# Preparing the first two blocks and the projection's weights inside the constants phase

### Which function is being tuned?

```python
def _layernorm(x, axis=-1, eps=1e-05):
    m = jnp.mean(x, axis=axis, keepdims=True)
    v = jnp.var(x, axis=axis, keepdims=True)
    return (x - m) / jnp.sqrt(v + eps)
...
x = x + attn_a(_layernorm(x), W_q, W_k, W_v, W_o, b_o)    # 16 heads, causal softmax
x = x + ffn(_layernorm(x), W_exp, ..., down_bias)         # butterfly, gelu, butterfly
x = x + attn_b(_layernorm(x), time_decay, ...)
x = x + ffn(_layernorm(x), W_exp, ..., down_bias)
# in attn_a:
    q = (x @ W_q).reshape(b, s, H, HD).transpose(0, 2, 1, 3)
    k = (x @ W_k).reshape(b, s, H, HD).transpose(0, 2, 1, 3)
    v = (x @ W_v).reshape(b, s, H, HD).transpose(0, 2, 1, 3)
```

### What does the change do?

The statistics, inverse deviation and normalisation of blocks 0 and 1, and the split of the weights, are done by the engines' programs of the constants phase. The semaphores and buffers that these need become shared by the two phases, and `chosen`, `other` and `exp_rows` move to the start of their region so that the weight halves can take their place once they are read. Later blocks are prepared as before, by the same functions under other names.

```diff
 # consts_phase
-        shelf = Shelf(nc, k.map.late, k.map.project_inputs)
+        shelf = Shelf(nc, k.map.late, k.map.project_early)
+        chosen = sb("chosen", [P, HT, P])
+        other = sb("other", [P, HT, P])
+        exp_rows = sb("exp_rows", [P, CT, HID])
...
 # its GpSimd program
             pool.wait_ge(made, 3)
+            for j in range(2):
+                k.inverse_std_of_input(pool, 0, j)
 # its VectorE program
-            def high_stages(which, x, stages, base):
+            def high_stages(which, x, stages, base, between=lambda m: None):
...
+                    between(m)
                     dve.wait_ge(high_done, base + (m + 1) * PAIRS * 2)
...
             low_paths(0)
             low_paths(1)
+            for j in range(2):
+                k.statistics_of_input(dve, 0, j)
+            for c in range(CT):
+                dve.wait_ge(k.w_high, c + 1)
+                dve.tensor_tensor(k.w_half[1][:, c], k.w_raw[:, c], k.w_half[0][:, c], ALU.subtract).then_inc(k.w_low, 1)
             dve.wait_ge(small_loaded, 4 * 16)
-            high_stages(0, up_x, range(LOW, STAGES), HIGH_OPS)
+            high_stages(0, up_x, range(LOW, STAGES), HIGH_OPS, lambda m: m < 2 and k.norm_of_input(dve, 0, m))
 # its ScalarE program, behind the copies of w_r and wo_turned
+            act.wait_ge(k.w_loaded, 3 * 16)
+            for c in range(CT):
+                act.activation(k.w_half[0][:, c], k.w_raw[:, c], ACT.Copy).then_inc(k.w_high, 1)
             act.wait_ge(composed, 1)
...
 # project_phase: GpSimd
-            inverse_std(0, 0)
-            inverse_std(0, 1)
 # VectorE
-            for j in range(2):
-                statistics(0, j)
-                norm(0, j)
-            for c in range(CT):
-                dve.wait_ge(w_high, c + 1)
-                dve.tensor_tensor(w_half[1][:, c], w_raw[:, c], w_half[0][:, c], ALU.subtract).then_inc(w_low, 1)
             low_half_of_turned(0, 0)
 # ScalarE
-            act.wait_ge(w_loaded, 3 * 16)
-            for c in range(CT):
-                act.activation(w_half[0][:, c], w_raw[:, c], ACT.Copy).then_inc(w_high, 1)
             turn(0, 0)
...
 # memory_map and shared_tensors
+    m.project_early = m.project_inputs - 8 * 1024 - 320
+    inputs = Shelf(nc, k.map.project_early, k.map.project_inputs)
+    k.xn_in = inputs("a_xn", [P, 2, TT, D])
...
+    k.w_half = [Shelf(nc, at, at + 6 * 1024)(f"w_half{i}", [P, CT, 3 * D], F32R)
+                for i, at in enumerate((k.map.late + 8 * 1024, k.map.late))]
+    def statistics_of_input(dve, b, j):
+        t = b * BPS + j
+        z = j % 2
+        wait(dve, k.a_x_loaded[z], 16 * (b * (BPS // 2) + j // 2 + 1))
+        for a in range(TT):
+            dve.bn_stats(stats[:, z, a], k.x_early[:, z, a]).then_inc(k.in_stat_step, 1)
+        wait(dve, k.in_stat_step, TT * (t + 1))
+        wait(dve, k.in_rstd_done, t - 1)
+        apart(dve)
+        for a in range(TT):
+            dve.bn_aggr(mean_var[:, z, a], stats[:, z, a]).then_inc(k.in_stats_done, 1)
+    def inverse_std_of_input(pool, b, j):
...
+        wait(pool, k.in_stats_done, TT * (t + 1))
+        apart(pool)
+        pool.tensor_scalar(var_eps[:, z], mean_var[:, z, :, 1], EPS, None, ALU.add).then_inc(k.in_eps_added, 1)
+        wait(pool, k.in_eps_added, t + 1)
+        pool.tensor_tensor(rstd[:, z], var_eps[:, z], k.minus_half[:], ALU.pow).then_inc(k.in_rstd_done, 1)
+    def norm_of_input(dve, b, j):
...
+        wait(dve, k.in_stats_done, TT * (t + 1))
+        wait(dve, k.in_rstd_done, t + 1)
+        wait(dve, k.in_turned, t - 1)
+        for a in range(TT):
+            dve.tensor_scalar(k.xn_in[:, z, a], k.x_early[:, z, a], mean_var[:, z, a, 0:1], rstd[:, z, a:a + 1],
+                              ALU.subtract, ALU.mult).then_inc(k.xn_in_done, 1)
```

More of the change, by code:

```diff
@@ L221, in consts_phase @@
         high_w = sb("high_weights", [P, 2, HIGH, HT // 2, 4])
-        chosen = sb("chosen", [P, HT, P])
-        other = sb("other", [P, HT, P])
         paths = sb("paths", [P, 2, HT, 2 * (P - 1)])
@@ L226, in consts_phase @@
         low_down = sb("low_down", [P, HID])
-        exp_rows = sb("exp_rows", [P, CT, HID])
         exp_cols = sb("exp_cols", [P, HT, D + 1])
@@ L525, in project_phase @@
     with ExitStack() as ctx:
-        sb = Shelf(nc, k.map.late, k.map.project_inputs)
+        sb = Shelf(nc, k.map.late + 16 * 1024, k.map.project_early)
         sem = lambda n: ctx.enter_context(nc.semaphore(n))
[L528 to L534, removed]
+        x_in, w_half, xn = k.x_early, k.w_half, k.xn_in
         xt = [sb(f"a_xt{i}", [P, 2, CT, BLK], F32R) for i in range(2)]
@@ L541, in project_phase @@
         ones_made = sem("a_ones_made")
[L542 to L547, removed]
+        xn_done, turned, w_low = k.xn_in_done, k.in_turned, k.w_low
         xt_done = sem("a_xt_done")
         xt_low = sem("a_xt_low")
-        w_high = sem("a_w_high")
-        w_low = sem("a_w_low")
         qk_done = sem("a_qk_done")
@@ L651, in body @@
                 if not (b == BATCH - 1 and j >= BPS - 2):
-                    inverse_std(b, j + 2) if j + 2 < BPS else inverse_std(b + 1, j + 2 - BPS)
+                    k.inverse_std_of_input(pool, *((b, j + 2) if j + 2 < BPS else (b + 1, j + 2 - BPS)))
                 if (b, j) == (0, 1):
@@ L658, in _ @@
         def _(dve):
[L659 to L679, removed]
             def second_part(b, j, lo, hi):
@@ L713, in body @@
                 if ahead:
-                    statistics(*ahead)
+                    k.statistics_of_input(dve, *ahead)
                 second_part(b, j, 0, CT)
                 if ahead:
-                    norm(*ahead)
+                    k.norm_of_input(dve, *ahead)
                 second_part(b, j, CT, 2 * CT)
@@ L1696, in shared_tensors @@
     k.w_raw = inputs("w_raw", [P, CT, 3 * D])
+    inputs = Shelf(nc, k.map.project_early, k.map.project_inputs)
+    k.xn_in = inputs("a_xn", [P, 2, TT, D])
+    stats = inputs("a_stats", [P, 2, TT, 6])
+    mean_var = inputs("a_mean_var", [P, 2, TT, 2])
+    var_eps = inputs("a_var_eps", [P, 2, TT])
+    rstd = inputs("a_rstd", [P, 2, TT])
+    k.w_half = [Shelf(nc, at, at + 6 * 1024)(f"w_half{i}", [P, CT, 3 * D], F32R)
+                for i, at in enumerate((k.map.late + 8 * 1024, k.map.late))]
     masks = Shelf(nc, k.map.masks, k.map.end)
@@ L1713, in shared_tensors @@
                              *[x[:, four] for x in k.down_half]))
+    def statistics_of_input(dve, b, j):
[10 more added lines that the diff above has]
+    def inverse_std_of_input(pool, b, j):
+        t = b * BPS + j
+        z = j % 2
+        wait(pool, k.in_stats_done, TT * (t + 1))
[4 more added lines that the diff above has]
+    def norm_of_input(dve, b, j):
+        t = b * BPS + j
+        z = j % 2
+        wait(dve, k.in_stats_done, TT * (t + 1))
[4 more added lines that the diff above has]
+                              ALU.subtract, ALU.mult).then_inc(k.xn_in_done, 1)
+    k.statistics_of_input, k.inverse_std_of_input = statistics_of_input, inverse_std_of_input
+    k.norm_of_input = norm_of_input
     def load_sums(sp, t):
@@ L1760, in shared_semaphores @@
     k.x_second = sem("x_second")
+    k.in_stat_step = sem("a_stat_step")
+    k.in_stats_done = sem("a_stats_done")
+    k.in_eps_added = sem("a_eps_added")
+    k.in_rstd_done = sem("a_rstd_done")
+    k.xn_in_done = sem("a_xn_done")
+    k.in_turned = sem("a_turned")
+    k.w_high = sem("a_w_high")
+    k.w_low = sem("a_w_low")
     k.parts_stored = [sem(f"a_stored{i}") for i in range(2)]
```

### Where does the old version spend its time?

How to read it: one execution, slowest core, us unless ns; L and a number is a source line. 1 busy time by engine, 2 the same in 40 slices (tenths; PEclk the granted TensorE clock), 3 DMA queues, 4 the chain that set the end, 5 groups by cost and what they waited for, 6 DMA issues and landing times. The chain is left out here.

```text
span 2746.8 us, 49597 instructions
## 1 busy us (share of the span) xinstructions
PE 2555.5 (93%) x18484; PEld 1595.1 (58%) x18484; DVE 2095.8 (76%) x3086; ACT 1704.2 (62%) x3167; POOL 561.1 (20%) x1208
## 2 busy tenths in 40 slices
PE   3798899999999999999999999769999999999999
PEld 2686334443344334433443343369999998888888
DVE  6667899999999999999999998054545576777674
ACT  4342477777777777777777777634443444555443
POOL 0111111211121112111211121134233212111111
PEclk7898699999999999999999999989999999999999
DMA  6595311331133213321332130321101000000000
GB/s 146 184 295 182 55 39 32 60 64 36 34 60 64 39 32 60 64 36 34 60 64 38 32 60 26 127 99 40 46 32 47 16 1 16 24 16 16 16 16 24
DMA packets 116445, 160.39 MB, mean 58 GB/s; under 512 B 42156, under 2 KB 75695, under 8 KB 110063
## 3 DMA queue, kind: packets, MB, share of 16 engines
q1 hardware_dynamic: 102750, 152.73, 22.4%
q10 hardware_dynamic: 13456, 4.50, 0.8%
HBM read 94.14 MB, written 61.34 MB: 57 GB/s over the span
## 5 line engine op out<-in xcount | busy, mean ns | idle before, releaser
L1046 ACT ACTIVATE prob<-p_score 128x512 f32<-128x512 f32 x2176 | 1132.5, 605 | 366.4 <-PE p_score L1070 366.1
L998 DVE TENSOR_REDUCE part_max<-p_peak 128x2 f32<-128x1024 f32 x896 | 1060.9, 1216 | 82.3 <-PE p_peak L1103 76.4
L1070 PE MATMUL p_score<-q_op,k_op 50*128 50x512 f32 (+3 forms) x2560 | 868.5, 417 | 58.8 <-DVE part_max L998 16.7
L1103 PE MATMUL p_peak<-k_op,q_op 48*128 48x512 f32 (+3 forms) x2560 | 873.3, 437 | 13.1 <-DVE part_max L998 10.4
L1070 PEld LDWEIGHTS p_score<-q_op,k_op 50*128 50x128 f32 x2560 | 406.2, 186 | 583.7 <-DVE part_max L998 323.3
L1126 PE MATMUL p_out<-prob,v_op 128*32 128x512 f32 (+3 forms) x5120 | 588.4, 541 | 0.0
L1103 PEld LDWEIGHTS p_peak<-k_op,q_op 48*128 48x128 f32 x2560 | 402.6, 190 | 28.9 <-DVE part_max L998 24.1
L1637 PE MATMUL d_y<-down_half,d_hidden 128*128 128x256 f32 x3072 | 382.2, 284 | 2.6 <-DVE d_hidden L1413 2.6
L1625 PE MATMUL d_h<-d_x_t,up_half 128*128 128x512 f32 x1536 | 370.5, 398 | 11.7 <-DVE d_x_t L1408 5.9
L1637 PEld LDWEIGHTS d_y<-down_half,d_hidden 128*128 128x128 f32 x3072 | 371.3, 190 | 4.0 <-DVE d_hidden L1413 3.1
L1625 PEld LDWEIGHTS d_h<-d_x_t,up_half 128*128 128x128 f32 x1536 | 285.8, 188 | 85.0 <-ACT d_gelu L1532 12.3
(11 more groups left out here) (125 smaller groups left out, 2196.7 us busy)
## 6 DMA issues: line engine op xcount, KB each, us to landing
q_op<-q_parts SPq DMA_DIRECT2D x96, 256.0 KB, 6.9
k_op<-k_parts SPq DMA_DIRECT2D x96, 256.0 KB, 7.1
q_parts<-a_parts SPq DMA_DIRECT2D x32, 512.0 KB, 3.9
k_parts<-a_parts SPq DMA_DIRECT2D x32, 512.0 KB, 6.0
ctx<-o_t SPq DMA_DIRECT2D x64, 256.0 KB, 2.4
x_early<-in_L_attn_a_x SPq DMA_DIRECT2D x16, 512.0 KB, 6.2
num<-ctx SPq DMA_DIRECT2D x64, 128.0 KB
inv_rows<-inv SPq DMA_DIRECT2D x64, 128.0 KB
```

What stands on the lines that cost most here:

```text
L998: dve.tensor_reduce(part_max[:, g, 2 * p:2 * p + 2, at], tile, AX.X, ALU.max)\
L1046: act.activation(prob[:, i % ST.PBUF, par, :], p_s[:, ST.place(z, s, par)], ACT.Exp, scale=SCALE)\
L1070: return pe.matmul(out[:, at:at + n], k_op[z][half(par, ROWS), p, kb * P:(kb + 1) * P], q_op[z][half(par, ROWS), p, q0:q0 + n], start=True ...
L1103: return pe.matmul(bank[:, at:at + n], q_op[y][half(par, PROD), p, q0:q0 + P], k_op[y][half(par, PROD), p, key:key + n], start=start, stop ...
```

### What were the times without the change?

| what | value |
|---|---|
| median of three runs | 2746.65 us (2743.05 to 2747.66) |
| the profiled execution, its own time | 2748.51 us |
| its span in the profile | 2746.8 us |
| TensorE busy | 2555.5 us (93%) |
| VectorE busy | 2095.8 us (76%) |
| ScalarE busy | 1704.2 us (62%) |
| GpSimd busy | 561.1 us (20%) |

### What was expected?

Nothing was taken to be at full rate at the change: the projection waits for its first input. 14.3 us off, less 2.5, 1.2 and 0.4 us, nets 10.2 us: 2736.5 us predicted, 80% range 2731.5 to 2743.

### Faster or slower?

Change in run time: -0.4%.

| | before | changed |
|---|---|---|
| median, six runs each | 2746.01 us (2743.05 to 2747.78) | 2734.55 us (2732.19 to 2736.5) |
| span of the profiled execution | 2746.8 us | 2733.5 us |

The ratio is 0.996 with a 95% interval of 0.995 to 0.997: 11.5 us less at the medians, against 10.2 us forecast. The two profiled spans lie further apart (13.3 us), but they are one execution each, and the runs of one kernel spread over 4 to 5 us.

What follows compares the result with a forecast made beforehand.

Steps and rivals of the forecast that it cites:

- Taken off before the transposes, 10.65 us: Start of the projection: 10.65 us from VectorE's statistics (70.66) to TensorE's first transposes (81.31) go, including 7.33 us waiting for GpSimd.
- Taken off between the first transposes and the first product, 3.6 us: In the projection: about 5.8 us of transpositions, copy and subtractions remain where 9.4 us stood, 3.6 us less.
- The up stages, the last work of VectorE in the constants, 2.5 us later: Constants: 5.7 us of added statistics and low weights, against 3.17 us of VectorE idling, start the stages 2.5 us later.
- Each normalisation between these stages costs 0.6 us: Constants: each 1.38 us normalisation partly fills a pause of about 0.8 us, costing about 0.6 us, so 1.2 us.
- The first instruction may add 0.4 us: Program start may add 0.4 us to the time.
- Net 10.2 us: Whole kernel: 14.3 us taken off, less 2.5, 1.2 and 0.4 us put on, leaves 10.2 us gained.
- The gain survives to the end: After the change's place: TensorE is busy 20.00 of 20 us, nothing tied to absolute time, so the gain should survive.
- The rival: GpSimd's 7.33 us wait reappears between up stages, TensorE equally late after the barrier: 2751 us; no chance of its own given.

### Why was the prediction right, and what carried it?

In the old kernel's trace the first product came 20.1 us after the projection began, and in the changed kernel's 5.6 us after, while the constants grew by only 2.3 us in these two traces. Of these 14.5 us, 7.8 us were waits for GpSimd: they went when its inverse deviation of the two blocks was left out of the old kernel and VectorE did two additions in its place (2736.2 us against 2744.5 us). And 5.6 us of the 7.8 us went when one unused addition behind GpSimd's partition broadcasts drew the change back to ordinary code into the constants (2740.9 against 2745.3 us). With only the inverse deviation and the normalisation put back into the projection, the changed kernel took 2743.4 us, which can't be told apart from the old one's 2744.5 us. The other 6.7 us are VectorE's own work on the two blocks and the weights; this is read from the traces and was not tried by itself.

Point by point:

- *Taken off before the transposes, 10.65 us.* Right: the transposes were the first thing that the projection did, at 73.00 us. The prediction took VectorE's wait of 7.33 us for GpSimd's answer and did not ask what it was. It is the same sum, but the mechanism was missing: 5.6 us of the wait were the change of code. The change also moved that into the constants, where GpSimd was idle for 16.3 us while the statistics were awaited; in the kernel with one addition it took 9.6 us. That it fell into such a gap was luck as far as the prediction goes; GpSimd's answer there came 0.2 us after the statistics.
- *Taken off between the first transposes and the first product, 3.6 us.* Right: 3.8 us (9.43 to 5.63 us). The prediction did not name the second block's own wait for GpSimd, 1.62 us of what went.
- *The up stages, the last work of VectorE in the constants, 2.5 us later.* This is the term that was mis-sized: they began at 55.22 instead of 53.84 us, 1.4 us later. The added work was as priced (5.3 us from 49.93 to 55.22 us, against 5.7), but VectorE came to it 0.7 us sooner than in the old kernel's trace, as its last loads of butterfly weights kept it waiting less. Nothing in the change touches these loads. Against the two other traces of kernels with the old constants, with GpSimd's part of the projection left out and with the one addition, the stages began 1.7 and 1.9 us later.
- *Each normalisation between these stages costs 0.6 us.* 0.4 us each: the last transposes of the constants, which follow the stages, came 2.23 us later; less the 1.38 us of the stages' start, 0.85 us are left for the two.
- *The first instruction may add 0.4 us.* 0.1 us: from the start of those transposes to the start of the projection it took 5.42 us before and 5.53 us after. In those two other traces it took 3.90 us, as TensorE did the transposes in 1.97 instead of 3.57 us at a higher granted clock (1.00 against 0.54 for the kernel without GpSimd's part and the old one).
- *Net 10.2 us.* By the traces 10.65 + 3.8 - 2.23 - 0.1 = 12.1 us at the first product, 11.75 us at the start of the attention. The first product itself gave 0.9 us back: it took 7.43 us instead of 6.55 us, with a granted clock of 0.75 against 0.87 over its time. What was put on depends on the pair of traces: the old kernel's projection began at 70.66 us, but at 68.79 us with GpSimd's part left out and at 68.61 us with the one addition, though VectorE and TensorE had the same work up to there. Against these two the constants grew by 4.2 and 4.4 us, where 4.1 us were forecast, and 10.2 and 10.1 us are left.
- *The gain survives to the end, as TensorE is busy without a pause afterwards.* Right: 11.5 us in the medians. That the 11.75 us of two single traces at the start of the attention lie so near to them is partly chance.
- *The rival: the GpSimd wait reappears between the up stages, and TensorE's first instructions behind the barrier are late by as much.* Neither came. GpSimd had both inverse deviations ready by 56.2 us, and the first normalisation ran at 58.40 us without a wait. TensorE started 0.8 us after ScalarE's last copy of the constants (72.20 to 73.00 us), as the first engine did in the old kernel (69.86 to 70.63 us).

The forecast of 2736.5 us missed the median by 2 us, 1.3 us of it in the gain and 0.6 us in the time before. One thing in it was right in the sum and misleading as a reason: the split of the projection's weights into a high half and a remainder. With the weights alone moved, the stretch from transposes to first product shrank by their 1.75 us, but the kernel's time did not move measurably (2744.5 us). With everything but the weights moved, it took 2732.6 us, not distinguishable from the full change: their split then hides under TensorE's transposes and ScalarE's copies (5.63 us from transposes to product with and without it). Moved to the constants as well, it lengthens the chain that ends them: from VectorE's statistics to the up stages it took 5.3 us with the split and 3.9 us without. The times show no gain for this.

How the compiler chooses the places of GpSimd's extra instruction, and whether the change needs the 7 to 10 us whatever else the chip does, was not tried. The traces have 7.1 to 8.6 us of "issue" ahead of the first broadcast, and 9.57 us ahead of the first ordinary operation behind the broadcasts. The Trainium skill bears on it ("GPSIMD Engine Reference", section 2.1, Instruction dispatch): GpSimd's kernels can be loaded while a program runs, and the first call to a freshly loaded one pays about 6 us with no instruction visible in the profile. The traces agree in kind, with longer times.

### What carries over to other kernels?

When an engine's idle time ends with "issue" and not with the operation it waited for, ask what code it had to change to; an unused operation of the needed kind, issued earlier in an idle stretch, pays for the change off the path (here 4.5 us for one operation, where the whole change gave 11.5 us). When work is moved ahead of a barrier to fill a gap, move only what the gap truly waits for: here the statistics, inverse deviation and normalisation, while the weights' split had a place of its own in the gap.

### What did the runs show of the hardware?

- TensorE's last 16 transposes of the constants took 3.57 us in the trace of the old kernel, and 1.97 us in that of the kernel without GpSimd's part, whose constants are the same code. The windows view has the granted clock as the third number from the end, as a share of full speed; first before, then the kernel without GpSimd's part:

```profile
65.00:67.00 2.00, 1.76 (x8) 1.76 (x9) 0.35 (x2) 1.54 (x4) 0.00 (x0) 0.54 0.53 204
```

```profile
65.00:67.00 2.00, 1.85 (x16) 1.61 (x16) 0.04 (x1) 2.00 (x5) 0.00 (x0) 1.00 0.71 273
```

  The clock was at its lower level (1.2 GHz) for most of that stretch in one and at 2.4 GHz in the other, behind the same work. From there to the start of the projection it took 5.42 against 3.90 us. So marks of two single traces carry 1.5 us of this, and distances inside the projection are safer to compare than absolute times. The transposes took 1.97 us also with the weights alone moved and with the one addition. They took 3.67 us in both traces with the normalisation in the constants (granted 0.50) and 3.28 us in the one with the statistics, but not the normalisation, there. Whether the lower clock is due to the change is open, as the old kernel's trace had it too for most of them.
